# A graph-convolution layer: all eight gathers of a step in one run on GpSimd, with both hidden-layer subtractions behind them

## The diff under test

In a pass of the loop, GpSimd issues all eight gathers of step zero in one run instead of four, the first subtraction, a subtraction for the edge embedding, and the other four. One increment of a semaphore that nobody waits for goes away.

```diff
                         pool.sem_inc(gathers_begun, 1)
-                        gathers(zero, 0, range(0, G // 2))
+                        gathers(zero, 0, range(G))
                         hid_less_first(zero)
                     if three_on is not None:
                         emb_less_second(three_on)
                     if zero is not None:
-                        pool.sem_inc(gathers_begun, 1)
-                        gathers(zero, 0, range(G // 2, G))
                         hid_less_second(zero)
```

## The computation

```python
xs, xd = (x[edge_src], x[edge_dst])
s1 = concatenate([xs[:, :8], xd[:, :8]])                 # (E, 16)
v1 = concatenate([xs[:, 8:], xd[:, 8:]]) as (E, 16, 3)
w = relu(emb @ fc1_w1 / sqrt(10)) @ fc1_w2 / 4           # (E, 512): Wss, Wvv, Wsv, Wvs, each (E, 16, 8)
vdot1 = einsum('euk,ek->eu', v1, sh1) / SQRT3
s_t = a1 * (einsum('eu,euw->ew', s1, Wss) + einsum('eu,euw->ew', vdot1, Wvv))
v_t = a1 * (einsum('eu,euw->ew', s1, Wsv)[:, :, None] * sh1[:, None, :] + einsum('euk,euw->ewk', v1, Wvs))
w2 = relu(emb @ fc2_w1 / sqrt(10)) @ fc2_w2 / 4          # (E, 384): six blocks (E, 8, 8)
# scal, gates, vecs from s_t, vdot2, v_t and w2 in the same manner
edge_out = concatenate([tanh(scal), vecs * tanh(gates)]) * norm[:, None]
x = layernorm(x + segment_sum(edge_out, edge_dst))
```

## Baseline

| | before |
|---|---|
| median of 3 runs | 8995.38 us (8993.03 to 9012.61) |
| profiled execution | 8951.81 us |
| its span | 8950.0 us |
| granted TensorE clock, mean | 0.908 |
| TensorE matmul busy | 7043.2 us (79%) |
| VectorE busy | 6450.7 us (72%) |
| GpSimd busy | 4736.9 us (53%) |
| ScalarE busy | 3839.5 us (43%) |
| gathers (line 540), 3224 of them | 3119.5 us busy, 968 ns each |
| first subtraction (line 529), 403 | 682 ns median |

### One profiled run, no edit

The page is one execution under the profiler, slowest core; times in us unless marked ns, Lnnn a source line. Parts: engine busy times, 40 slices in busy tenths (PEclk is TensorE's granted clock), DMA queues, the critical chain, the costliest instruction groups (busy, mean ns, idle before and its releaser), DMA issues.

```text
span 8950.0 us, 228647 instructions
## 1 busy us (share of the span) xinstructions
PE 7043.2 (79%) x74250; PEld 6492.0 (73%) x74250; DVE 6450.7 (72%) x8536; ACT 3839.5 (43%) x9682; POOL 4736.9 (53%) x6059
## 2 busy tenths in 40 slices
PE   1888888888888788887878888778888888887885
PEld 1777777777777777777777777777777777777774
DVE  4777777777777777777777777777777777777775
ACT  2444444444444444444444444444444444444441
POOL 2555555555555555555555555555555555555551
PEclk9998998999989999999998999999988999999997
DMA  3111111111111111111111111111111111111110
GB/s 70 41 39 38 40 39 39 40 39 40 38 39 40 39 40 39 40 38 41 38 39 40 38 41 38 39 40 38 38 39 40 38 40 39 39 41 38 41 38 18
DMA packets 774813, 353.63 MB, mean 40 GB/s; under 512 B 639256, under 2 KB 723192, under 8 KB 774391
## 3 DMA queue, kind: packets, MB, share of 16 engines
q1 hardware_dynamic: 671605, 300.11, 13.0%
q0 software_dynamic: 103168, 53.03, 4.6%
HBM read 298.94 MB, written 4.01 MB: 34 GB/s over the span
## 4 chain that ended last, share of the span: by engine, by line
PE 35%; issue 22%; DVE 17%; another core or an unknown queue 16%; ACT 3%; DVEq 3%; POOL 2%; SPq 1%; ACTq 0%; DMA 0%; POOLq 0%
PE p L839 18%; PE pw L834 8%; DVE prods L1116 4%; PE p L920 3%; DVE prods L1120 2%; DVE prods L1143 2%; PE pt L822 2%; POOL nodes L540 1%; PE ph L813 1%; PE ph L802 1%; DVE prods L1127 1%; DVEq L1334 1%; ACT hid_parts L648 1%; DVE VT L1192 1%
## 5 line engine op out<-in xcount | busy, mean ns | idle before, releaser
L839 PE MATMUL p<-identity,prods 128*128 128x128 f32 x29016 | 4027.0, 294 | 287.3 <-issue 282.0
L839 PEld LDWEIGHTS p<-identity,prods 128*128 128x128 f32 x29016 | 3614.9, 155 | 381.8 <-issue 362.4
L540 POOL DMA_INDIRECT nodes<-in_x,idx x3224 | 3119.5, 968 | 983.1 <-issue 970.9
L834 PE MATMUL pw<-w_stack,hid_t 96*128 96x128 bf16 x22568 | 1926.8, 230 | 891.5 <-issue 537.3
L834 PEld LDWEIGHTS pw<-w_stack,hid_t 96*128 96x128 bf16 x22568 | 1485.8, 103 | 1202.7 <-issue 778.4
L503 POOL TENSOR_TENSOR vr<-V,r 128x384 f32<-128x384 f32 x403 | 348.0, 864 | 2416.6 <-DVE r L1103 2416.6
L1168 DVE TENSOR_TENSOR prods<-pw,VT 128x1536 f32<-128x1536 f32 x403 | 707.7, 1756 | 590.9 <-remote 423.0
L1158 DVE TENSOR_TENSOR prods<-pw,M 128x1024 f32<-128x1024 f32 x806 | 978.0, 1214 | 187.4 <-remote 184.3
L660 ACT ACTIVATE hid_t<-pt 96x1024 bf16<-96x1024 bf16 x806 | 823.0, 1021 | 401.4 <-remote 301.7
L1143 DVE TENSOR_TENSOR prods<-pw,S 128x1024 f32<-128x1024 f32 x403 | 492.1, 1221 | 696.5 <-remote 669.4
L1135 DVE TENSOR_TENSOR prods<-pw,S 128x1024 f32<-128x1024 f32 x403 | 489.5, 1215 | 619.8 <-remote 580.2
(11 more groups left out here) (127 smaller groups left out, 8579.9 us busy)
## 6 DMA issues: line engine op xcount, KB each, us to landing
dstb<-in_dst SPq DMA_DIRECT2D x403, 504.0 KB
nodes<-in_x,idx POOLq DMA_INDIRECT x3224
emb_stack<-emb_parts SPq DMA_DIRECT2D x2418, 20.0 KB
emb<-in_emb_t SPq DMA_DIRECT2D x403, 40.0 KB
idx<-in_src SPq DMA_DIRECT2D x403, 4.0 KB, 1.6
xw<-x SPq DMA_DIRECT2D x403, 7.9 KB
vecs<-in_vec SPq DMA_DIRECT2D x403, 12.0 KB
late_dst<-in_dst SPq DMA_DIRECT2D x403, 4.0 KB
```

The source lines that it names most:

```text
L540: nc.gpsimd.indirect_dma_start(nodes[:, p, t, side, :], None, x, bass.IndirectOffsetOnAxis(ap=idx[:, p, side, t:t + 1], axis=0)).then_inc( ...
L834: mm = nc.tensor.matmul(pw[:, slot, t, :], hid_t[:, layer, a.par, t, :], w2_stack[:, lo:lo + W], start=True, stop=True)
L839: return nc.tensor.matmul(out, column, identity[:, :], start=first, stop=last, is_transpose=True)
```

## A guess before measuring

The prediction took a loop through all engines as the bound: copy at 14.0 us plus 8.2 us gives at least 22.2 us, put at 22.6 us a pass, 1.1 us over today, times 403 is 440 us: 9430 us, range 9190 to 9680 us.

## On the chip

Change in run time: +11.2%.

| | before | after |
|---|---|---|
| median | 9003.72 us (8993.03 to 9012.61, 8 runs) | 10010.98 us (10010.04 to 10012.43, 8 runs) |
| ratio | | 1.1119, 95% interval 1.1107 to 1.1131 |
| span of the profiled execution | 8950.0 us | 10009.3 us |
| granted TensorE clock, mean | 0.908 | 0.842 |

The change costs 1007 us, 2.5 us in each of 403 passes. The predicted 9430 us, and the range up to 9680 us, were too low. The page of the kernel after; in the second part each digit is a fortieth of the span.

A forecast was written before the change was run, and what follows sets the result against it.

The forecast's parts named there:

- A pass is bound by a loop through the engines, no engine is full: Whole loop: a loop through all the engines sets the pass, 21.5 us on average, with no engine full.
- Four more gathers of 1.25 us ahead of the first subtraction put the first subtraction at 12.7 us and the rounding at 13.4 us: GpSimd and ScalarE after VectorE's directions: 5.0 us more gathers move the subtraction from 7.7 to 12.7 us, rounding to 13.4.
- The copy of the vector sums follows at 14.0 us: ScalarE: the copy, next in order after the rounding, starts about 14.0 us after the directions; a pass takes at least 22.2 us.
- Nothing is saved: the instructions are the same: GpSimd's reordered pass: the change saves no time, since the same instructions run.
- Some passes lose more in TensorE's gaps behind the copy, mean 22.6 us: TensorE behind the copy: gaps the wait cannot hide lift the mean pass from at least 22.2 to 22.6 us.
- 8.2 us: From the copy's start to VectorE's next directions: 8.2 us, read in one late-sums pass, added to 14.0 for 22.2 us.
- The strongest way to the other side: the sums are late anyway in most passes, and the wait hides in that: Copy already near 14 us in most passes, wait absorbs TensorE's gaps: mean 21.5 us, time 9000 us; chance of same 0.06.

## Looking back

### Why the direction was right and the size was not

The main cause of the measured slowdown is that two things each hold the same point of the pass, and the change brought both. TensorE takes the vector sums' copy 16.7 us after VectorE's directions instead of 11.6 us, and the pass grows from 21.5 to 24.1 us. The later of the two is this: without a pause in the eight gathers, TensorE's matmuls come out almost one at a time, and their signals late, until about 2 us after the last gather. The other is ScalarE's wait for the late first subtraction. With ScalarE's rounding moved behind the copies, which takes off its wait alone, the changed kernel took 9913.74 us (1.1292 of the kernel before beside it); with an unused addition of 1.27 us between the fourth and the fifth gather alone, 10013.49 us (1.1403); with both, 8607.87 us (0.9568), 4.3% below the kernel before.

- *A pass is bound by a loop through the engines, no engine is full.* Right: no engine is fuller than before (TensorE 75% for 79%, VectorE 63% for 72%), and the time rose by 11%.
- *Four more gathers of 1.25 us ahead of the first subtraction put the first subtraction at 12.7 us and the rounding at 13.4 us.* Right: 12.6 and 13.3 us. ScalarE's idle time for that subtraction rose from 299.9 to 1650.4 us.
- *The copy of the vector sums follows at 14.0 us.* It came at 14.7 us, because the sums themselves were not there. In a kernel with four of the gathers replaced by additions of about the same length the copy did come at 14.1 us, and it took 9497.03 us in its one run: what was priced was this kernel.
- *Nothing is saved: the instructions are the same.* Behind this stands the step that failed: the sum has no term for what eight gathers in one run do to TensorE, and so puts at nothing the loss of the break in them. I treated the subtractions between the gathers as work with a place in a queue, and not as a pause. That pause, 1.2 to 3.6 us between the fourth and the fifth gather, was what let TensorE catch up. Over 394 passes of the kernel before, the copy started more than 13 us after the directions in 71 of the 173 with a break of 1.24 us or less, and in 2 of the 221 with a longer one. With only the embedding's subtraction moved behind the gathers, which leaves a break of 0.86 us, and the first one as early as ever, the kernel took 9807.60 us, 11.7% over the kernel before beside it. With the whole change, the gaps ahead of the fills' matmuls that the profile calls "issue" went from 537.3 to 1519.2 us.
- *Some passes lose more in TensorE's gaps behind the copy, mean 22.6 us.* I looked for those gaps behind the copy. They stood ahead of it, between 8 and 14.5 us after the directions, in nearly every pass. The term behind the copy was too small as well: from the copy to the next directions it was not 8.2 us but 9.3 us. There, 2.0 us pass before TensorE uses the copy, since fill 5, which is in front of it in TensorE's order and waits for the product of fill 3, was late as well. The 8.2 us came from one pass, and were low for its kind: over the 59 of 394 passes of the kernel before in which the copy started more than 14 us after the directions, it was 8.6 us, and they took 23.4 us. In the kernel with additions in place of four gathers it was 8.8 us, and there TensorE's granted clock is 0.50 of full speed, its lower level of 1.2 GHz, in the wait and for 3 us behind it in the pass looked at; in the changed kernel the stretch from 6015 to 6018 us has 0.50 too.
- *The strongest way to the other side: the sums are late anyway in most passes, and the wait hides in that.* It did not come. But the sign was there to be read: in the profile before, the copy had already waited 586.0 us for the sums in 156 places. The pass read for the price had late sums and took 22.9 us; I used it as the template of what ScalarE's wait does, and did not ask what made the sums late in it. The pass read for the first subtraction had them too:

```profile
4520.80 0.38 ACT L665 ACTIVATE vs_t<-p 128x256 f32<-128x256 f32 x1 [5.78 <-remote]
...
4529.71 0.16 DVE L1103 TENSOR_TENSOR r<-vecs,inv 128x24 f32<-128x24 f32 x1
```

Two limits that end at nearly the same moment (14.5 us for the sums, 14.1 us for ScalarE, each where it was left alone) do not add up: with the gathers' limit alone the kernel took 9913.74 us, with ScalarE's alone 9497.03 us, with both 10010.98 us, where the kernel before took 8785.42 us beside the first two and 9003.72 us beside the third. So every kernel that took away one of them was still slow.

That it is gathers that hold TensorE is shown: with additions in place of four of them, and GpSimd at least as busy, the eight matmuls that had stretched over 5.9 us ran in 0.61 us. How they do it is open. The Trainium skill, in "SBUF — State Buffer", section "Who interferes with whom", has it that "DMA never contends with a compute engine", and that TensorE shares its ports with none. By that rule alone the gathers would leave TensorE alone; the measurement, 1519.2 us of unexplained idle time ahead of the fills' matmuls against 196.1 us with one pause, decides otherwise, though not that SBUF's ports are where they meet. A reload of TensorE's code in each pass is unlikely: the trace has 41 packets on the instruction queues in the whole run, 20 and 21 of them. The Trainium skill, in "Runtime: NRT & Kernel Launch", section "Instruction fetch mechanics", says that the sequencer fetches its code through a DMA queue of its own, and by that these packets are where it would show. Signals are late too: in the changed kernel the semaphore of a fill that VectorE's product needs went up 7.8 us behind the end of the fill's record in the median pass, and more than 3 us behind in 373 of 402; with the addition after the fourth gather it was 2.0 us, and never more than 2.2 us. But the profile models the ends of matmuls, so whether they were really done by then is open, and so is whether issuing the gathers or their transfers do it.

### What to carry to other kernels

Small work that stands between gathers on GpSimd may be doing a second job, as a gap in which other engines get through; before grouping gathers, look at whether idle time put down to "issue" or "remote" lies over them. When a wait is moved, ask of each engine in the loop what else would arrive at that same moment, for two equal limits hide each other, and an experiment that takes away one of them shows almost nothing. Take both away in one kernel before dropping a theory; here that was also the fastest kernel of all: a pause of about 1.25 us in the middle of the gathers, and nothing on ScalarE waiting in front of a copy on the path.

### What the runs showed of the hardware

- While eight gathers run without a break, there are up to 1.2 us between TensorE's matmuls of 0.22 us. An addition of 1.27 us after the fourth gather (1.44 us without a gather) took the unexplained idle time ahead of the fills' matmuls from 1519.2 to 196.1 us. A break of 0.86 us was too short: the kernel before with it took 9807.60 us. With ScalarE's wait moved off the path too, the addition after the second gather gave 9049.10 us and after the fourth 8607.87 us.
- A semaphore of TensorE went up 7.8 us after the end of its matmul's record, as the median over the passes of the changed kernel (2.1 us in the kernel before). Here the end of a matmul's record was no proof that its result could be used.
- TensorE's mean granted clock fell from 0.908 to 0.842 with the longer waits, and was 0.937 in the kernel with both edits.
